# Router logits carried as eight more columns of two projections, and the router's beats regrouped, in a fused attention and mixture-of-experts kernel

## The chip, the cores and the metric

The kernel runs as one program on one core of a Trainium2 chip. The metric is the device time of one execution in microseconds (us). Three runs of the kernel before gave 1736.22, 1738.77 and 1740.03 us; their median, 1738.77 us, is the time that the change is held against. Five engines work side by side, each through its own instructions in order: PE multiplies matrices (PEld loads its weights), DVE, ACT and POOL work on vectors, SP issues transfers. An instruction that waits for a semaphore holds up everything behind it on its engine.

## The reference

The reference is two residual layers on an input of 2 x 2048 tokens of 256 features in f32. The first is a three-branch sparse attention. The second, which the change touches, is grouped causal attention followed by a top-2 mixture of 8 experts:

```python
h = _rmsnorm(x, ln1_w)
qkv = jnp.einsum('bsh,oh->bso', h, wqkv)
...
x = x + jnp.einsum('bso,ho->bsh', attn, wo)
h = _rmsnorm(x, ln2_w).reshape(-1, HID)
logits = jnp.einsum('th,eh->te', h, gate_w)
rprobs = jax.nn.softmax(logits.astype(jnp.float32), axis=-1)
topw, topi = jax.lax.top_k(rprobs, TOPK)
...
for e in range(E):
    g = jax.nn.silu(h @ w1.T) * (h @ w3.T)
    out = out + jnp.einsum('tf,hf->th', g, w2[e]) * wfull[:, e:e + 1]
```

The layer's input x is itself the layer norm of the first layer's output. A logit is therefore a linear function of two things that are each multiplied by a matrix earlier: the normed token (multiplied by wqkv) and the attention result (multiplied by wo), up to one factor per token, the root of the second rms norm.

## The kernel before

The 4096 tokens are 32 tiles of 128 partitions. The program is a row of stages: 1 to 4 are the first layer, 4 also turns the second layer's small weights; stage 6 projects queries, keys and values and computes the causal attention; stage 7 (lines 1780 to 2275) does the output projection, the second norm, the routing and the sorting of tokens; stage 8 runs the experts over 71 tiles of sorted tokens.

Stage 7 is written by hand as one function per engine (`route_sync`, `route_pool`, `route_pe`, `route_act`, `route_dve`), each a loop over **beats**. A beat deals with one group of G = 4 tiles, and there are NQ = 8 groups and LATE = NQ + 3 = 11 beats. For a group q, the work is, step by step:

- PE `turn_attended` (L1949) transposes the attention result, two tiles at a time; ACT `attended_out` (L2055) copies it out; PE `project` (L1958) multiplies it by wo, two tiles (8 recorded matmuls) at a time.
- ACT `normal` (L2068) computes the normed input of the group into `xl`, a buffer of four tiles; DVE `attended` (L2137) adds it to the projection, which gives the new state x2.
- PE `turn_h` (L1968) transposes x2, ACT `h_out` (L2061) copies it, and PE `logits` (L1983) multiplies it by the gate `gws`.
- ACT `squares` (L2076) sums the squares of x2; POOL `root2` (L1897, L1900) takes the inverse root.
- DVE `soften` (L2154 to 2157) scales the logits, ACT `exponential` (L2081) follows, DVE `records` (L2165) scales x2 into the records that are sent, DVE `choose` (L2171 to 2204) finds the two experts and their weights.
- PE `ranks` (L1995, L1996) counts the tokens before each token in its expert; DVE `settle` (L2210 to 2217) makes the row numbers `slots`; in beat 2 `spare_hot` (L2227) adds eight operations for one group.
- POOL `scatter` (L1910) sends each tile twice with an indirect DMA to its expert's queue: 8 issues a group, 64 in all, with `root2` of a later group between the two halves.

Beside this the 48 pieces of the experts' weights are loaded by SP through a ring of four buffers, transposed by PE (`turn_weights`, L2013, four matmuls a piece) and copied out by ACT (`weights_out`, L2096); `weights_in` spreads them over the beats in quarters, 4 a beat and 8 in the last three. Stage 8 starts when all 64 scatters have landed and its first loads from the queue are through.

In beat b of the kernel before, the groups lie far apart: the projections of group b, the turned state and logits and the squares of group b - 1, the softmax, choice, ranks and settling of group b - 2, the scatters of group b - 3. On ACT this order stands in the loop as

```python
for j in range(2):
    if beat < NQ:
        attended_out(2 * beat + j)
    if 1 <= beat <= NQ:
        h_out(2 * (beat - 1) + j)
    weights_out(ws[j * quarter:(j + 1) * quarter])
    ...
if 1 <= beat <= NQ:
    squares(beat - 1)
```

## Time and profile before

| | us |
|---|---|
| median of three runs | 1738.77 |
| profiled execution, its own time | 1730.77 |
| its span, first to last instruction | 1729.1 |
| start of stage 7 (first instruction of SP in it) | 1212.56 |
| end of the last scatter's issue | 1335.78 |
| first matmul of the experts | 1345.54 |
| mean granted clock of TensorE, share of full | 0.968 |

In the page, PE is busy for 94% of the span, DVE for 67%, ACT for 54% and POOL for 32%. These are averages over stages of different kinds: stage 6 takes some 950 us and stage 8 some 365 us, and PE fills both. Stage 7 lies between them and takes about 125 us. A timeline row gives the start, the time from the start of the first to the end of the last instruction of a run of equal ones, the engine, line and operation, and in brackets the idle time before it with the instruction that ended it. Successive operations of one engine overlap a little at their ends, so a row's duration is somewhat longer than the step to the next row.

### The profile page before, as it was taken

Reading aid. Unit: us, or ns where it says so; the run is one execution under the profiler, and the core shown is the slowest. Engines: PE = TensorE matmul, PEld = TensorE weight load, DVE = VectorE, ACT = ScalarE, POOL = GpSimd, SP = SyncE. Lnnn points to the kernel's source line nnn. Section 1 sums busy time; section 2 is a strip of 40 time slices with the busy share of each in tenths; the row PEclk is TensorE's granted clock in tenths of the full one; section 3 lists DMA queues with packets and bytes.
Section 4 is the critical chain, followed back from the end, with each engine's and each line's share of the span. In section 5 each row is a group of like instructions: output and inputs, shape, how many; then the busy total and the mean of one; then the engine's idle time right before and its main releaser. Section 6 shows DMA issues by size and latency. Waiting matters only on the chain. (4 is left out here: it accounts for less than half of the span.)

```text
span 1729.1 us, 29571 instructions
## 1 busy us (share of the span) xinstructions
PE 1624.7 (94%) x9040; PEld 807.7 (47%) x9040; DVE 1166.1 (67%) x3195; ACT 931.3 (54%) x2069; POOL 556.0 (32%) x842
## 2 busy tenths in 40 slices
PE   7899989899999999999999999998995899999996
PEld 3367655333333333334333343332884455565554
DVE  6722788899888888888888888870685344343342
ACT  6134544166676776676676766667573333333332
POOL 3530338163515003030030300000377344444443
PEclk9999999799999999999999999999895899999999
DMA  5000000311030300303003030000378677777774
GB/s 165 1 7 19 2 1 7 62 36 28 2 62 2 62 2 1 62 2 62 2 1 62 2 62 2 1 1 1 120 234 276 122 129 130 131 130 129 129 126 71
DMA packets 252195, 105.77 MB, mean 61 GB/s; under 512 B 208064, under 2 KB 247880, under 8 KB 252040
## 3 DMA queue, kind: packets, MB, share of 16 engines
q1 hardware_dynamic: 233296, 80.62, 22.0%
q0 software_dynamic: 13392, 18.49, 6.3%
q10 hardware_dynamic: 5352, 4.76, 0.8%
q8 instruction: 77, 1.26, 0.3%
q14 instruction: 78, 0.64, 0.1%
HBM read 30.88 MB, written 23.67 MB: 32 GB/s over the span
## 5 line engine op out<-in xcount | busy, mean ns | idle before, releaser
L1677 ACT ACTIVATE prob<-pS 128x512 f32<-128x512 f32 (+3 forms) x1280 | 582.3, 542 | 267.5 <-PE pS L1563 176.2
L1734 DVE TENSOR_REDUCE mx<-pM 128x1 f32<-128x512 f32 x768 | 501.6, 685 | 71.3 <-PE pM L1543 68.1
L1543 PE MATMUL pM<-KT,QT 96*128 96x512 bf16 (+3 forms) x1280 | 434.1, 356 | 16.5 <-DVE mx L1734 5.5
L1559 PE MATMUL pS<-QT,KT 99*128 99x512 bf16 (+3 forms) x1280 | 422.9, 352 | 6.8 <-ACT prob L1677 1.8
L2440 PE MATMUL bank<-w13T,QKV 128*128 x568 | 257.2, 596 | 15.4 <-ACT QKV L2467 15.4
L1730 DVE CUSTOM_DVE_ANT_0 junk<-pM,mask_row 128x128 bf16<-128x128 f32 (+3 forms) x512 | 239.9, 483 | 41.7 <-PE pM L1543 41.1
L1578 PE MATMUL pO<-prob,VV 128*32 128x512 f32 (+3 forms) x2560 | 267.8, 536 | 0.0
L1543 PEld LDWEIGHTS pM<-KT,QT 96*128 96x128 bf16 x1280 | 124.5, 98 | 208.5 <-DVE mx L1734 79.1
L1468 POOL CAST mpart<-mneg 128x16 bf16<-128x16 f32 x32 | 6.8, 213 | 653.9 <-DVE mneg L1742 653.9
L1559 PEld LDWEIGHTS pS<-QT,KT 99*128 99x128 bf16 x1280 | 123.6, 97 | 184.0 <-ACT prob L1677 140.2
L2500 DVE TENSOR_TENSOR QKV<-QKV,bank 128x512 f32<-128x512 f32 x71 | 48.8, 687 | 235.5 <-issue 200.2
L2421 POOL DMA_INDIRECT out_dram<-QKV x71 | 111.8, 1575 | 199.7 <-ACT QKV L2482 144.3
L2440 PEld LDWEIGHTS bank<-w13T,QKV 128*128 128x128 f32 x568 | 108.6, 191 | 123.5 <-issue 120.0
L2482 ACT ACTIVATE QKV<-bank,QKV 128x256 f32<-128x256 f32 x71 | 33.7, 474 | 206.2 <-DMA out_dram<-QKV 156.3
L2451 PE MATMUL bank<-w2T,QKV 128*128 x568 | 134.4, 379 | 2.4 <-DVE QKV L2514 2.4
L2451 PEld LDWEIGHTS bank<-w2T,QKV 128*128 128x128 f32 x568 | 107.8, 190 | 47.2 <-issue 36.2
L1578 PEld LDWEIGHTS pO<-prob,VV 128*32 128x32 f32 x2560 | 67.1, 109 | 130.4 <-ACT prob L1677 63.5
L1563 PE MATMUL pS<-mask_kq,identb 128*128 128x128 bf16 x512 | 112.3, 221 | 0.0
L2409 POOL COPY QKV<-QKV 128x512 uint16<-128x512 uint16 x71 | 81.4, 1146 | 18.1 <-issue 10.7
L1910 POOL DMA_INDIRECT queue<-QKV x64 | 65.1, 1018 | 20.9 <-issue 17.3
L2467 ACT COPY QKV<-QKV 128x512 uint16<-128x512 uint16 x71 | 53.5, 754 | 20.0 <-DMA QKV<-QKV 18.5
L1563 PEld LDWEIGHTS pS<-mask_kq,identb 128*128 128x128 bf16 x512 | 50.7, 99 | 28.6 <-issue 0.6
(356 smaller groups left out, 1947.3 us busy)
## 6 DMA issues: line engine op xcount, KB each, us to landing
raw<-in_ffn_w_dram SPq DMA_DIRECT2D x48, 256.0 KB, 4.0
QKV<-queue SPq DMA_DIRECT2D x71, 136.0 KB, 2.5
out_dram<-x ACTq DMA_DIRECT2D x8, 512.0 KB, 4.7
x<-_attn_hidden_states_dram SPq DMA_DIRECT2D x14, 256.0 KB, 5.5
QKV<-QKV SPq DMA_TRANSPOSE x142, 3.2
QT<-mrow SPq DMA_DIRECT2D x128, 3.0 KB
out_dram<-QKV POOLq DMA_INDIRECT x71, 3.9
wc_s<-in_attn_Wc_dram SPq DMA_DIRECT2D x1, 1024.0 KB, 8.1
```

Of the source, the lines that this page charges most:

```text
L1543: last = nc.tensor.matmul(pM[:, bank, 0:w], QT[0:ROWS, par, h, qt * P:(qt + 1) * P], KT[0:ROWS, par, 512 * part:512 * part + w], start=Tru ...
L1559: last = nc.tensor.matmul(pS[:, p % NSC, lo:512], KT[0:ROWS + 3, par, kt * P:(kt + 1) * P], QT[0:ROWS + 3, par, h, 512 * c + lo:512 * c + ...
L1563: last = nc.tensor.matmul(pS[:, p % NSC, lo:lo + P], identb[:, :], mask_kq[:, :], start=False, stop=True)
L1578: last = nc.tensor.matmul(pO[32 * h:32 * h + 32, lo:512], VV[:, gi % 2, kt, :], prob[:, n % RING, h, lo:512], start=(kt == 0), stop=(kt == ...
L1677: nc.scalar.activation(prob[:, n % RING, h, lo:512], pS[:, p % NSC, lo:512], ACT.Exp, scale=SCALE).then_inc(s.head_exp, 1)
L1730: nc.vector.tensor_tensor_reduce(junk[:, plan.count[item] % 2, 0:w], pM[:, plan.bank[item], 0:w], mask_row[:, 512 - w:512], 1.0, -3e38, AL ...
L1734: nc.vector.reduce_max(mx[:, h, qt, part:part + 1], pM[:, plan.bank[item], 0:w], AX.X).then_inc(s.unit_max, 1)
L1910: nc.gpsimd.indirect_dma_start(out=v.queue[:, :], out_offset=bass.IndirectOffsetOnAxis(ap=slots[:, t, a:a + 1], axis=0), in_=QKV[:, t, 0:R ...
L2409: nc.gpsimd.tensor_copy(xp[:, j % 2, :].rearrange("p (a n) -> p a n", a=2), apart(xq[:, j % R, 0:H], C)).then_inc(s.x_parts, 1)
L2421: nc.gpsimd.indirect_dma_start(out=v.out_rows[:, :], out_offset=bass.IndirectOffsetOnAxis(ap=tail[:, j % RT, E:E + 1], axis=0), in_=y[:, j ...
L2440: last = nc.tensor.matmul(pH[:, j % 2, a, :], xqT[:, j % 2, c * P:(c + 1) * P], w13T[:, c, bass.ds(e * (2 * FFN) + a * FFN, FFN)], start=( ...
L2451: last = nc.tensor.matmul(pY[:, j % 2, 0:H], gT[:, j % 2, f * P:(f + 1) * P], w2T[:, f, bass.ds(e * H, H)], start=(f == 0), stop=(f == FC ...
```

## The change

It computes the logits without transposing x2. The gate, times ln2_w and with its mean taken out, becomes eight more columns of the query-key-value weights (`wqkvT`, 392 columns), and wo times the gate becomes eight more columns of `woT` (264 columns). Stage 4 makes these columns: one more small transposed weight, four small matmuls (`output_gate`), a few DVE operations and two ACT copies. Stage 6's projection and its ACT copy get 8 columns wider, and `residual_norm` on POOL gets two more operations of 128 x 32. In stage 7 a small DVE operation, `routed`, scales the eight columns that stage 6 left in `QKV`, and `attended` adds 264 columns instead of 256, so that the logits come out of the same addition as x2. `turn_h`, `h_out` and `logits` are gone. The projections get three PSUM banks, one tile in each, where they had four half banks.

The beats are regrouped: squares and root move from the beat after a group's projections into the same beat, the softmax and choice from two beats behind to one, the scatters from three to two; ranks and settling stay two behind. LATE goes from 11 to 10, and the weights begin one beat earlier. ln2_w's row is loaded at the start of stage 7 instead of stage 6.

```diff
+                        for c in range(C):
+                            last = nc.tensor.matmul(pQK[:, 1, m * E:(m + 1) * E], raw[:, 3 + c, m * P:(m + 1) * P],
+                                                    v.gws[:, c, :], start=(c == 0), stop=(c == C - 1))
                     last.then_inc(s.wT_mm, 1)
 
                 for m in range(C):
...
+                    if t == FIRST + 7:
+                        output_gate()
...
+                    act.wait_ge(s.wT_mm, 8)
+                    nc.scalar.copy(v.woT[:, :, H:H + E], pQK[:, 1, 0:C * E].rearrange("p (c n) -> p c n", c=C)
                                    ).then_inc(s.wT_out, 1)
...
+                    nc.gpsimd.tensor_tensor(eps, rstd, vare[:, :], ALU.mult).then_inc(s.norm1, 1)
+                    pool.wait_ge(s.norm1, 5)
+                    nc.gpsimd.tensor_tensor(eps, eps, rms[:, :], ALU.mult).then_inc(s.norm1, 1)
+                    pool.wait_ge(s.norm1, 6)
...
-                            last = nc.tensor.matmul(pS[:, t % NSC, 0:QKVW], xT[:, i % 2, j, c, :], wqkvT[:, c, :],
+                            last = nc.tensor.matmul(pS[:, t % NSC, 0:QKVW + E], xT[:, i % 2, j, c, :], wqkvT[:, c, :],
...
-    LATE = NQ + 3
+    LATE = NQ + 2
     R = 4
+    SX = 3
...
         red = sb("red7", [P, 5, G], F32, ctx)
         top = sb("top7", [P, G, 8], F32, ctx)
...
 
         def weights_in(beat):
...
-                    root2(beat - 1)
-                if beat >= 3:
-                    scatter(beat - 3, 4, 4)
+            for beat in range(LATE):
+                if beat >= 2:
+                    scatter(beat - 2, 0, 4)
+                if beat < NQ:
+                    root2(beat)
+                if beat >= 2:
+                    scatter(beat - 2, 4, 4)
             pool.wait_ge(s.acc_in, 16 * NQ)
 
         def route_pe(pe):
...
                 pe.wait_ge(s.aT_out, i + 1)
-                if i >= 2:
-                    pe.wait_ge(s.x2, 2 * i - 2)
                 for j in range(2):
+                    t = 2 * i + j
+                    if t >= SX:
+                        pe.wait_ge(s.x2, t - SX + 1)
                     for c in range(C):
-                        last = nc.tensor.matmul(pX[:, 2 * (i % 2) + j, :], aT[:, i % 2, j, c, :], v.woT[:, c, :],
+                        last = nc.tensor.matmul(pX[:, t % SX, :], aT[:, i % 2, j, c, :], v.woT[:, c, :],
                                                 start=(c == 0), stop=(c == C - 1))
                     last.then_inc(s.proj, 1)
-
-            def turn_h(i):
-                pe.wait_ge(s.x2, 2 * i + 2)
...
                     if beat < NQ:
                         project(2 * beat + j)
-                    if 1 <= beat <= NQ:
-                        logits(2 * (beat - 1) + j)
                     if j == 0:
                         turn_weights(ws[2 * quarter:3 * quarter])
                 if beat == NQ + 1:
                     total()
-                if 2 <= beat <= NQ + 1:
+                if beat >= 2:
                     ranks(beat - 2)
                 turn_weights(ws[3 * quarter:])
-                if beat == 3:
+                if beat == 2:
                     spare_tokens()
 
         def route_act(act):
...
@@ -2098,32 +2089,33 @@
             for beat in range(LATE):
                 ws = list(weights_in(beat))
                 quarter = len(ws) // 4
-                if beat == NQ + 1:
+                if beat == NQ:
                     act.wait_ge(s.proj, T)
-                    act.wait_ge(s.logits, T // 2)
                     nc.scalar.activation(turned[:, :], ones[:, 0:1].to_broadcast([P, E * REC]), ACT.Copy,
                                          scale=0.0).then_inc(s.pad_zero, 1)
-                for j in range(2):
-                    if beat < NQ:
-                        attended_out(2 * beat + j)
-                    if 1 <= beat <= NQ:
-                        h_out(2 * (beat - 1) + j)
-                    weights_out(ws[j * quarter:(j + 1) * quarter])
-                    if j == 0 and 2 <= beat <= NQ + 1:
-                        exponential(beat - 2)
-                    if j == 0 and beat < NQ:
-                        normal(beat)
+                if beat < NQ:
+                    attended_out(2 * beat)
+                if beat == 0:
+                    normal(0)
+                weights_out(ws[0:quarter])
+                if beat < NQ:
+                    attended_out(2 * beat + 1)
+                weights_out(ws[quarter:2 * quarter])
+                if beat < NQ:
+                    squares(beat)
                 if 1 <= beat <= NQ:
-                    squares(beat - 1)
+                    exponential(beat - 1)
                 weights_out(ws[2 * quarter:3 * quarter])
+                if beat + 1 < NQ:
+                    normal(beat + 1)
                 if beat == LATE - 1:
                     act.wait_ge(s.pads_known, 2)
                     for e in range(1, E, 2):
                         row = act.value_load(v.pad_at[0:1, e:e + 1], min_val=0, max_val=E * CAP)
                         act.dma_start(v.queue[bass.ds(row, P), :], padr[:, e, :]).then_inc(s.padded, 16)
                 weights_out(ws[3 * quarter:])
-                if 2 <= beat <= NQ + 1:
-                    q = beat - 2
+                if 1 <= beat <= NQ:
+                    q = beat - 1
...
-                    dve.wait_ge(s.proj, t - t % 2 + 2)
-                    nc.vector.tensor_tensor(QKV[:, t, 0:H], xl[:, t % G, :], pX[:, t % G, :], ALU.add).then_inc(s.x2, 1)
+                    dve.wait_ge(s.routed, q + 1)
+                    dve.wait_ge(s.proj, t + 1)
+                    nc.vector.tensor_tensor(QKV[:, t, 0:H + E], xl[:, t % G, :], pX[:, t % SX, :], ALU.add).then_inc(s.x2, 1)
+
+            def routed(q):
+                four = slice(G * q, G * q + G)
+                if q >= 1:
+                    dve.wait_ge(s.x2, G * q)
+                nc.vector.tensor_tensor(xl[:, :, H:H + E], QKV[:, four, ROUTED:ROUTED + E], bc(v.norm1[:, 0, four]),
+                                        ALU.mult).then_inc(s.routed, 1)
 
             def residual(q):
                 four = slice(G * q, G * q + G)
...
@@ -2148,10 +2148,10 @@
             def soften(q):
                 four = slice(G * q, G * q + G)
                 dve.wait_ge(s.rstd2, q + 1)
-                dve.wait_ge(s.logits, 2 * q + 2)
+                dve.wait_ge(s.x2, G * q + G)
                 if q >= 1:
                     dve.wait_ge(s.ex, q)
...
                 dve.wait_ge(s.resid, q + 1)
+                if q == 0:
+                    dve.wait_ge(s.ln_in, 16)
...
 
             nc.vector.memset(prior[:, 0, :], 0.0).then_inc(s.prior0, 1)
-            dve.wait_ge(s.ln_in, 16)
-            for c in range(C):
-                nc.vector.tensor_scalar(gws[:, c, :], v.gwT[:, c, :], ln2c[:, c:c + 1], None,
-                                        ALU.mult).then_inc(s.gw_ready, 1)
+            routed(0)
             for beat in range(LATE):
-                if 2 <= beat <= NQ + 1:
-                    soften(beat - 2)
-                    records(beat - 2)
-                    choose(beat - 2)
-                if beat == 4:
+                if beat == 3:
                     spare_out()
                 if beat < NQ:
                     attended(beat)
-                if 2 <= beat <= NQ + 1:
+                if beat + 1 < NQ:
+                    routed(beat + 1)
+                if 1 <= beat <= NQ:
+                    soften(beat - 1)
+                    records(beat - 1)
+                if beat >= 2:
                     settle(beat - 2)
                 if beat == 2:
                     spare_hot()
+                if 1 <= beat <= NQ:
+                    choose(beat - 1)
                 if beat < NQ:
                     residual(beat)
             dve.wait_ge(s.total, 1)
```

**On ACT**, in the middle of stage 7, the kernel before has these rows in one beat (`turned` are the copies of `attended_out` and `h_out`, `w13T` those of the weights, L2081 the exponential, `xl` is written by `normal`, L2076 are the squares, L2128 sends token rows):

```order
L2055 COPY turned<-bank 128x512
L2061 COPY turned<-bank 128x512
L2096 COPY w13T<-bank 128x2x2x128
L2081 ACTIVATE wqkvT<-wqkvT 128x32
L2068 ACTIVATE xl<-x,norm 128x256 x4
L2055 COPY turned<-bank 128x512
L2061 COPY turned<-bank 128x512
L2096 COPY w13T<-bank 128x2x2x128
L2076 ACTIVATE wqkvT,QKV<-QKV 128x256 x4
L2096 COPY w13T<-bank 128x2x2x128 x2
L2128 DMA out_dram<-x 128x4x256
```

Nothing in this row of work waits for an addition of the same beat.

After the change a beat on ACT reads as follows; `w2T<-x,norm` is `normal`, whose buffer now lies in that tile:

```order
L2051 COPY turned<-bank 128x512
L2087 COPY w13T<-bank 128x2x2x128
L2051 COPY turned<-bank 128x512
L2087 COPY w13T<-bank 128x2x2x128
L2066 ACTIVATE wqkvT,QKV<-QKV 128x256 x4
L2071 ACTIVATE wqkvT<-wqkvT 128x32
L2087 COPY w13T<-bank 128x2x2x128
L2058 ACTIVATE w2T<-x,norm 128x256 x4
L2087 COPY w13T<-bank 128x2x2x128
L2120 DMA out_dram<-x 128x4x256
```

The squares of a group, which stood behind the copies of the next group's attention result, now stand ahead of them, and so does `normal`, which stood between the two copies.

**On DVE**, before, from the end of `choose` to the start of the next `soften` (L2137 the four additions, L2210 to 2217 settling, L2142 the residual):

```order
L2203 TENSOR_TENSOR wqkvT<-wqkvT,wts 128x32 x2
L2204 TENSOR_TENSOR QKV<-wqkvT 128x4x8
L2137 TENSOR_TENSOR QKV<-xl,bank 128x256 x4
L2210 SCALAR_TENSOR_TENSOR place<-iota,bank 128x32
L2214 TENSOR_TENSOR wqkvT<-wqkvT,place 128x64
L2216 TENSOR_REDUCE rowsf<-wqkvT 128x2x4
L2217 CAST QKV<-rowsf 128x4x2
L2142 TENSOR_TENSOR x<-x,QKV 128x1024
L2154 TENSOR_TENSOR wqkvT<-bank,QKV 128x32
```

The additions stand behind the whole of `choose`, and settling follows them at once.

After the change DVE runs, from the four additions (L2130) over `routed` (L2136), `soften`, `records` (L2166) and settling (L2211 to 2218) to the start of `choose`:

```order
L2130 TENSOR_TENSOR QKV<-w2T,bank 128x264 x4
L2136 TENSOR_TENSOR w2T<-QKV,norm 128x4x8
L2154 TENSOR_TENSOR wqkvT<-QKV 128x32
L2156 TENSOR_REDUCE red<-wqkvT 128x4
L2157 TENSOR_TENSOR wqkvT<-wqkvT,red 128x32
L2166 SCALAR_TENSOR_TENSOR QKV<-QKV,ln_b 128x256 x4
L2211 SCALAR_TENSOR_TENSOR place<-iota,bank 128x32
L2215 TENSOR_TENSOR wqkvT<-wqkvT,place 128x64
L2217 TENSOR_REDUCE rowsf<-wqkvT 128x2x4
L2218 CAST QKV<-rowsf 128x4x2
L2172 TENSOR_REDUCE red<-wqkvT 128x4
```

The additions lead the beat, and settling has moved ahead of `choose`, behind the softmax and the records of the group one later than its own.

## Rows read from the trace of the kernel before

**Rows 1.** Chain of waits, end of stage 7 (start us, us, what).
```profile
1334.82 2.44 DMA queue<-QKV
...
1345.54 12.70 PE bank L2440 x24
```

**Rows 2.** Timeline of POOL in stage 7 (start, duration, operation, idle before and releaser).
```profile
1237.80 1.13 POOL L1910 DMA_INDIRECT queue<-QKV  x1 [2.35 <-DVE QKV L2217]
...
1246.57 0.25 POOL L1897 TENSOR_SCALAR QKV<-QKV 128x4 f32<-128x4 f32 x1 [3.66 <-ACT wqkvT L2076]
...
1259.58 0.20 POOL L1897 TENSOR_SCALAR QKV<-QKV 128x4 f32<-128x4 f32 x1 [1.29 <-ACT wqkvT L2076]
...
1315.54 0.96 POOL L1910 DMA_INDIRECT queue<-QKV  x1 [0.30 <-issue]
...
1334.82 0.96 POOL L1910 DMA_INDIRECT queue<-QKV  x1 [0.30 <-issue]
```

**Rows 3.** Timeline of DVE in stage 7.
```profile
1219.53 0.75 DVE L2137 TENSOR_TENSOR QKV<-xl,bank 128x256 f32<-128x256 f32 x2 [0.97 <-PE bank L1958]
...
1237.34 2.18 DVE L2227 TENSOR_SCALAR w2T<-w2T,absent 128x128 f32<-128x128 f32 x8
...
1265.52 1.67 DVE L2165 SCALAR_TENSOR_TENSOR QKV<-QKV,ln_b 128x256 f32<-128x256 f32 x4
...
1272.88 0.18 DVE L2210 SCALAR_TENSOR_TENSOR place<-iota,bank 128x32 f32<-128x32 f32 x1
...
1273.61 0.17 DVE L2217 CAST QKV<-rowsf 128x8 int32<-128x8 f32 x1
```

**Rows 4.** Timeline of ACT, beat 7 of stage 7.
```profile
1286.65 0.23 ACT L2081 ACTIVATE wqkvT<-wqkvT 128x32 f32<-128x32 f32 x1 [2.47 <-DVE wqkvT L2157]
...
1286.79 2.06 ACT L2068 ACTIVATE xl<-x,norm 128x256 f32<-128x256 f32 x4
...
1288.75 0.56 ACT L2055 COPY turned<-bank 128x512 f32<-128x512 f32 x1
...
1290.17 0.42 ACT L2076 ACTIVATE wqkvT<-QKV 128x256 bf16<-128x256 f32 x1
...
1291.78 0.57 ACT L2096 COPY w13T<-bank 128x512 f32<-128x512 f32 x1
```

**Rows 5.** Timeline of PE in stage 7.
```profile
1235.96 0.60 PE L1949 MATMUL bank<-ident,QKV 128*128 128x128 f32 x4
...
1238.86 1.89 PE L1958 MATMUL bank<-woT,turned 128*128 128x256 f32 x8
...
1243.96 3.68 PE L1958 MATMUL bank<-woT,turned 128*128 128x256 f32 x8 [1.58 <-ACT turned L2055]
...
1250.94 1.09 PE L1949 MATMUL bank<-ident,QKV 128*128 128x128 f32 x4
...
1289.37 1.99 PE L1958 MATMUL bank<-woT,turned 128*128 128x256 f32 x8 [1.46 <-ACT turned L2055]
...
1298.49 1.69 PE L1983 MATMUL bank<-gws,turned 128*128 128x8 f32 x8 [1.45 <-issue]
```

**Rows 6.** Windows of 4 us: busy time of PE, PEld, DVE, ACT, POOL, granted clock, DMA.
```profile
1242.00:1246.00 4.00, 2.42 (x9) 1.83 (x8) 3.62 (x27) 4.00 (x13) 0.91 (x1) 0.76 0.55 157
...
1250.00:1254.00 4.00, 4.00 (x25) 4.00 (x25) 3.11 (x8) 1.40 (x3) 3.08 (x4) 0.61 0.93 275
...
1254.00:1258.00 4.00, 3.90 (x27) 3.60 (x25) 3.07 (x25) 4.00 (x10) 3.08 (x4) 0.96 0.79 236
...
1298.00:1302.00 4.00, 3.48 (x17) 3.45 (x18) 3.61 (x22) 3.13 (x12) 3.19 (x4) 0.58 0.89 315
```

**Rows 7.** Costliest groups of instructions of stage 7, lines of the turned state and logits.
```profile
L1983 PE MATMUL bank<-gws,turned 128*128 128x8 f32 x128 | 16.8, 258 | 1.6 <-issue 1.4
...
L1968 PE MATMUL bank<-ident,QKV 128*128 128x128 f32 x64 | 10.3, 286 | 0.2 <-DVE QKV L2137 0.2
```

**Rows 8.** Instructions of line L1511, the projection of stage 6.
```profile
L1511 PE MATMUL pS<-wqkvT,prob x128: 484/486/848, 264.6 to 320.2; 128*128 128x384 f32 x128
```

More of the change, by code:

```diff
@@ L852, in weight_rows @@
         def weight_rows(n):
-            return E if n == 5 else P
+            return E if n >= 5 else P
         with nc.Block() as block:
@@ L932, in turn_weight @@
                         pe.wait_ge(s.wT_out, n - 1)
-                    src = scaled[:, n, :] if n < 3 else raw[0:rows, n, :]
+                    src = scaled[:, n, :] if n < 3 else raw[:, n, :] if n < 5 else scaled[0:rows, n - 2, :]
                     for c in range(C):
@@ L936, in turn_weight, with output_gate @@
                                                    ident[0:rows, 0:rows])
+                    last.then_inc(s.wT_mm, 1)
+                def output_gate():
+                    pe.wait_ge(s.wT_out, 6)
+                    for m in range(C):
+                        for c in range(C):
+                            last = nc.tensor.matmul(pQK[:, 1, m * E:(m + 1) * E], raw[:, 3 + c, m * P:(m + 1) * P],
+                                                    v.gws[:, c, :], start=(c == 0), stop=(c == C - 1))
                     last.then_inc(s.wT_mm, 1)
@@ L1106, in stages_layer2 @@
     with ExitStack() as late:
-        ln2_b = sb("ln2_b", [P, H], F32, late)
-        woT, gwT = v.woT, v.gwT
+        woT = v.woT
         mv5 = sb("mv5", [P, T, 2], F32, late)
@@ L1346, in _ @@
             def _(sp):
-                sp.dma_start(v.ln2_b[:, :], u.ln2_w.partition_broadcast(P)).then_inc(f.small_in, 16)
                 sp.dma_start(cosb[:, :, :], u.cos_t.rearrange("(t p) n -> p t n", p=P)).then_inc(f.small_in, 16)
@@ L1815, in stage7 @@
         turned = sb("turned7", [P, E * REC], F32, ctx)
-        aT, hT = (turned[:, 4 * C * P * n:4 * C * P * (n + 1)].rearrange("p (i j c n) -> p i j c n", i=2, j=2, c=C)
-                  for n in range(2))
+        aT = turned[:, 0:4 * C * P].rearrange("p (i j c n) -> p i j c n", i=2, j=2, c=C)
         padr = turned[:, :].rearrange("p (e w) -> p e w", e=E)
-        ln2c = sb("ln2c", [P, C], F32, ctx)
-        gws = sb("gws", [P, C, E], F32, ctx)
         raw = sb("raw8", [P, R, 512], F32, ctx)
@@ L1933, in route_pool @@
             pool.wait_ge(s.ids_in, 2)
-            for beat in range(1, LATE):
-                if beat >= 3:
-                    scatter(beat - 3, 0, 4)
-                if beat <= NQ:
-                    root2(beat - 1)
-                if beat >= 3:
-                    scatter(beat - 3, 4, 4)
+            for beat in range(LATE):
[5 more added lines that the diff above has]
+                    scatter(beat - 2, 4, 4)
             pool.wait_ge(s.acc_in, 16 * NQ)
@@ L2029, in route_pe @@
                         turn_attended(2 * beat + j)
-                    if 1 <= beat <= NQ:
-                        turn_h(2 * (beat - 1) + j)
                     turn_weights(ws[j * quarter:(j + 1) * quarter])
@@ L2055, in attended_out @@
                 nc.scalar.copy(aT[:, i % 2], pA[:, :, :, :]).then_inc(s.aT_out, 1)
-            def h_out(i):
-                act.wait_ge(s.hT_mm, i + 1)
-                if i >= 2:
-                    act.wait_ge(s.logits, i - 1)
-                nc.scalar.copy(hT[:, i % 2], pH[:, :, :, :]).then_inc(s.hT_out, 1)
             def normal(q):
```

99 lines of the change are left out of this document (44 added, 55 removed).

## The prediction

> **What bounds the kernel now.** I read the chain of waits first. Through stage 7 it hops between PE, DVE, ACT and POOL, and it ends there with the last scatter and its landing, from which the experts follow within 10.7 us (1334.82 to 1345.54) [rows 1]. After that every step is PE in the experts, which the change leaves alone. So the question is how much earlier or later the last scatter goes out, and all else is small.
>
> The timeline of POOL comes next [rows 2]. The first scatter goes out at 1237.80, the last ends at 1334.82 + 0.96 = 1335.78. Without a gap, 16 scatters take 15 steps from 1315.54 to 1334.82, 1.285 us each. A root pair takes 1.52 us (1259.58 to the next scatter at 1261.10). A group of 8 scatters with a root pair is 8 x 1.285 + 1.52 = 11.8 us: that is POOL's pace, and six roots lie among the 64 scatters, so they need 64 x 1.285 + 6 x 1.52 = 91.4 us at least. They took 98.0; the idle times of 3.66 and 1.29 us before roots, where ACT's squares were late, are most of the difference. POOL is hence near the bound from the first scatter on, and two numbers decide: **when the first scatter goes, and whether each later group is ready within 11.8 us.**
>
> **What one beat takes after the change.** In the order of the change, ACT runs the four squares of a group behind the group's additions, then the exponential, a weights copy, `normal` of the next group, another weights copy, and only then the copy of the next attention result. The next projections need that copy, the next additions need those projections and `normal`. So a beat is one closed loop: ACT's row, then PE's, then the additions. Before, the squares belonged to the beat before, and no operation in ACT's row had to wait for its own beat's additions.
>
> ACT's part, by the steps from start to start: squares 1291.78 - 1290.17 = 1.61, exponential 0.14, `normal` 1288.75 - 1286.79 = 1.96, two weights copies and one attention copy at 0.57, 0.48 in a row [rows 4]: 1.61 + 0.14 + 0.48 + 1.96 + 0.48 + 0.57 = 5.2 us. PE's part: transposes of the second pair, a weights piece, two tiles, a weights piece, two tiles. Four transposes take 0.60, a pair of tiles 1.89, times 264/256 is 1.95 [rows 5]. Three times 0.60 and twice 1.95 is 5.7, less 0.15 for each of four overlaps is 5.1 us at 2.4 GHz. At 1.2 GHz the same are 1.09 and 3.68 x 264/256 = 3.80 [rows 5], so 10.9 - 0.6 = 10.3 us. The last addition is 0.4 (0.75 for two, [rows 3]), and the handovers between engines, which no row isolates, I put at 0.3 in all, between 0 and 1. A beat is 5.2 + 5.1 + 0.7 = **11.0 us** with PE at 2.4 GHz throughout, and 16.2 us with PE at 1.2 GHz throughout. The first is just under POOL's 11.8, the second far over it.
>
> **Which clock.** PE loses 16.8 us of logits and 10.3 us of transposes in this stage [rows 7]. This work lay in the places where PE would have waited. Without it a beat holds at full clock six groups of transposes at 0.45, two pairs of tiles at 1.8 and the ranks at 0.45, that is 6.8 us, and waits 4 to 5 us, most of it in a row during ACT's part. The trace shows what pauses do. A pause of 1.58 us ahead of 1243.96, which came behind matmuls of only 8 columns, was followed by a granted clock of 0.76 in the window 1242 to 1246 and the 3.68 us pair; the clock was 0.61 in 1250 to 1254 and 0.96 from 1254, after transposes without a break. A pause of 1.45 us ahead of 1298.49 gave 0.58. But one of 1.46 us ahead of 1289.37 cost nothing: that pair took 1.99 [rows 5, 6]. So of three pauses a third as long as the new ones two dropped the clock to 1.2 GHz, and I expect the longer ones to do it in every beat. The clock then returns within the burst. A weights piece, one transposed pair and one projection at the low level cost 0.49 + 0.49 + 1.85 = 2.8 us more, without the projection 1.0; I take 2.5, nearer the larger, since at 1243.96 the whole pair went by slowly. A beat is 13.5 us.
>
> The Trainium skill has a rule against this change: in TensorE: Matmul & The Clock Gate, section "HAM oscillation — how this bites in real kernels", a kernel whose bursts are shorter than the waits between them starts every burst at the low clock. By that rule all five beats that count below pay 2.5 us; by the rows, where one pause of three went unpunished, a third of them would fall back to 11.8, and the sum below would be 5 x 1.7 / 3, some 3 us, less.
>
> **The sum.** Beat 0 has no weights and its PE row is the old one up to its last addition, which ends at 1219.53 + 0.75 = 1220.3 [rows 3]. Then squares, `normal` and the copy, 1.61 + 1.96 + 0.57 + 0.1 = 4.2, to 1224.5; PE and the additions with the clock lost, 5.1 + 2.5 + 0.4 = 8.0, to 1232.5; ACT 5.3, to 1237.8; PE again 8.0, to 1245.8, the last addition of beat 2. DVE still has `routed` and the three small operations of `soften` (four of 0.24, the step between 1272.88 and 1273.61), the records 1.67, and settling 1273.61 + 0.17 - 1272.88 = 0.9 [rows 3]: 3.5 us more. **First scatter 1249.3, 11.5 us later than before**, although the groups stand a beat closer together.
>
> Groups 0 to 5 then follow the beat, five steps of 13.5, plus 1.2 of the eight operations in beat 2 (2.18, [rows 3]) that now lie ahead of `choose`: group 5 starts at 1249.3 + 67.5 + 1.2 = 1318.0. Beats 8 and 9 have no projections; POOL's 11.8 and eight weights pieces a beat remain, 12 us each; the last eight scatters are 10.3. The last ends at 1318.0 + 24 + 10.3 = 1352.3, against 1335.78: **16.5 us more.** What follows it is the same. The weights start a beat earlier and have longer beats, so they don't end last.
>
> The rest: stage 6's 128 matmuls are 2% wider, of 0.34 a step (two thirds of 0.486, they overlap), some 0.9 us in all [rows 8], beside rotations on DVE and POOL; if that cover were gone, 0.9. Two more operations on POOL in stage 6 and stage 4's additions lie beside PE; I give all of these 0.5, between 0 and 2. ln2_w's load was never waited for, 0.
>
> The sum is +17: 1730.77 + 17 = 1747.8 us against the profiled execution's own time. The median of the runs lies 8 us above that one, and I carry that over: 1738.77 + 17 = **1755.8 us**. A measurement of this kernel tells about 0.2%, 3.5 us, from no change.
>
> **Rivals.**
> (1) *The clock holds.* The waits stay too short or PE's runs too dense, beats go at POOL's 11.8. First scatter 1224.5 + 5.5 + 5.3 + 5.5 + 3.5 = 1244.3, then 91.4 of POOL: 1335.7, and 0.5 elsewhere: 1739 us, at most 1742. For it speaks 1289.37, against it 1243.96 and 1298.49 [rows 5].
> (2) *The clock stays down.* Beats of 16.2: first scatter 1224.5 + 10.7 + 5.3 + 10.7 + 3.5 = 1254.7, the last ends at 1254.7 + 81 + 24 + 10.3 = 1370.0, +34: 1773 us. Against it: the clock came back after 1250 to 1254 [rows 6] in transposes alone.
> (3) *Faster.* ACT's row hides beside PE, a beat of the start takes PE's own 6.8 us, and POOL runs without the gaps that it had. First scatter 1220.3 + 2 x 6.8 + 3.5 = 1237.4, the last ends 91.4 later at 1328.8, -7: 1732 us. It decides at a first scatter before 1335.8 - 91.4 = 1244.4 and no gap behind it. For it speaks that 27 us of PE work go; against it, that squares and `normal` both wait for the additions, so nothing of ACT's 5.2 can start early.
>
> **How the numbers follow.** The forecast, pauses that cost the clock in most beats, has 0.74; within it the loss of 1.0 to 2.8 a beat spans +9 to +19, and longer slow stretches reach to +27. Rival 1 has 0.12, mostly as no measurable change; rival 2 0.08; rival 3 0.06. The range 1742 to 1766 leaves out rivals 2 and 3 and little more. Faster 0.06, same 0.10, slower 0.84.
>
> **What would show it.** The first scatter near 1249 on the old scale; scatters of groups 1 to 5 in steps above 12 us with POOL waiting for the slots; ACT waiting for the last addition before its squares in each beat; PE waiting for ACT's copy of the attention result, with granted clocks under 0.8 in windows of stage 7 where they were 1.00. A first scatter before 1244 with POOL busy through would make the prediction wrong, as would steps of 11.8 with the clock at 1.00.

## The result, and the profile after

The changed kernel takes 1753.32 us, the median of four runs (1750.83 to 1757.62), against 1737.87 us for the kernel before (four runs). The ratio is 1.0093, with a 95% interval of 1.0070 to 1.0115: slower by 15.5 us. The forecast was 17 us slower, 1755.8 us in a range of 1742 to 1766.

The profiled executions stand 20.6 us apart (spans of 1749.7 and 1729.1), 5 us more than the medians: the one before took 1730.77, 7.1 us below its median, the one after 1751.40, 1.9 us below. Of the 20.6, 18.3 us lie in stage 7 up to the first expert matmul, 0.9 in stages 4 and 6, and 0.4 come back behind the first expert matmul. Another 1.9 lie ahead of stage 4, in code that the change does not touch; in the ten kernels of this study that share these stages, stage 7 starts anywhere between 1214.6 and 1221.0, so a shift of 2 us can't be told from none. All times below that are called relative count from the first instruction of POOL in stage 7.

| relative us in stage 7 | before | forecast | after |
|---|---|---|---|
| first scatter | 25.2 | 36.7 | 35.7 |
| step from group 0 to group 1 | 15.7 | 14.7 | 18.0 |
| the next four steps, mean | 12.6 | 13.5 | 13.6 |
| the last two steps | 11.8, 10.4 | 12, 12 | 12.5, 10.9 |
| end of the last scatter | 123.2 | 139.7 | 141.6 |
| first expert matmul | 133.0 | | 151.2 |

The groups of instructions of stage 7 after the change (1212 to 1370; columns: line, engine, operation, names, shapes, count, busy us and mean ns, then the idle time ahead of them and who ended it):

```profile
L1934 POOL DMA_INDIRECT queue<-QKV x64 | 68.3, 1067 | 42.7 <-DVE QKV L2218 24.9 <-issue 17.8
L1983 PE MATMUL bank<-woT,turned 128*128 128x264 f32 x128 | 40.2, 471 | 0.0
...
L1973 PE MATMUL bank<-ident,QKV 128*128 128x128 f32 x64 | 13.7, 354 | 16.5 <-ACT turned L2051 15.5 <-PEq L1369 1.1
L2130 DVE TENSOR_TENSOR QKV<-w2T,bank 128x264 f32<-128x264 f32 x32 | 13.7, 429 | 34.2 <-PE bank L1983 34.2
...
L2066 ACT ACTIVATE wqkvT<-QKV 128x256 bf16<-128x256 f32 x32 | 12.9, 404 | 40.0 <-DVE QKV L2130 40.0
```

These rows are the closed loop. ACT's squares wait 40.0 us for DVE's additions, the additions 34.2 us for PE's projections, PE's transposes 15.5 us for ACT's copies, and nearly all of each wait has one releaser. The projections (L1983) waited for nothing, so the three banks did not hold them up. In the kernel before, the squares waited for nothing, the additions 9.7 us, and the transposes 0.9 us for ACT:

```profile
L2076 ACT ACTIVATE wqkvT<-QKV 128x256 bf16<-128x256 f32 x32 | 13.0, 418 | 0.0
L2137 DVE TENSOR_TENSOR QKV<-xl,bank 128x256 f32<-128x256 f32 x32 | 11.5, 414 | 9.7 <-PE bank L1958 9.7
L1949 PE MATMUL bank<-ident,QKV 128*128 128x128 f32 x64 | 11.3, 306 | 2.0 <-PEq L1344 1.1 <-ACT turned L2055 0.9
```

The logits and the transposes of x2 [rows 7] are gone, 27 us of PE work, and the time went up.

POOL's timeline, the first scatters of groups 0, 1 and 2, and the last scatter of all:

```profile
1250.99 1.13 POOL L1934 DMA_INDIRECT queue<-QKV  x1 [13.44 <-DVE QKV L2218]
...
1268.99 0.96 POOL L1934 DMA_INDIRECT queue<-QKV  x1 [5.81 <-DVE QKV L2218]
...
1282.03 0.96 POOL L1934 DMA_INDIRECT queue<-QKV  x1 [0.79 <-DVE QKV L2218]
...
1355.94 0.96 POOL L1934 DMA_INDIRECT queue<-QKV  x1 [0.30 <-issue]
```

POOL waits for the places (L2218) ahead of each of the groups 0 to 5, where it was near its own pace before [rows 2]. One beat on ACT, from the squares to the next group's first attention copy:

```profile
1278.01 0.42 ACT L2066 ACTIVATE wqkvT<-QKV 128x256 bf16<-128x256 f32 x1 [5.11 <-DVE QKV L2130]
...
1279.62 0.21 ACT L2071 ACTIVATE wqkvT<-wqkvT 128x32 f32<-128x32 f32 x1
1279.73 0.56 ACT L2087 COPY w13T<-bank 128x512 f32<-128x512 f32 x1
1280.20 2.08 ACT L2058 ACTIVATE w2T<-x,norm 128x256 f32<-128x256 f32 x4
1282.18 0.56 ACT L2087 COPY w13T<-bank 128x512 f32<-128x512 f32 x1
1282.65 0.58 ACT L2051 COPY turned<-bank 128x512 f32<-128x512 f32 x1
```

From 1278.01 to the end at 1283.23 ACT takes 5.2 us without a gap. PE then goes on in the same beat:

```profile
1283.28 1.12 PE L1973 MATMUL bank<-ident,QKV 128*128 128x128 f32 x4 [2.21 <-ACT turned L2051]
1284.19 1.06 PE L2013 MATMUL bank<-ident,raw 128*128 128x128 f32 x4
1285.04 3.46 PE L1983 MATMUL bank<-woT,turned 128*128 128x264 f32 x8
1288.34 0.60 PE L2013 MATMUL bank<-ident,raw 128*128 128x128 f32 x4
1288.77 1.95 PE L1983 MATMUL bank<-woT,turned 128*128 128x264 f32 x8
```

The first three rows run at about half the speed of the last two; the granted clock of these stretches says why (columns: stretch, length, busy time and count of each engine, PEclk, DMA share, GB/s):

```profile
1282.00:1286.00 4.00, 2.72 (x11) 2.52 (x12) 3.56 (x26) 2.88 (x6) 3.05 (x4) 0.50 0.62 197
1286.00:1290.00 4.00, 4.00 (x17) 3.25 (x16) 1.64 (x4) 0.00 (x0) 3.65 (x4) 0.74 0.43 136
1290.00:1294.00 4.00, 2.23 (x18) 1.93 (x17) 3.40 (x12) 2.68 (x11) 3.08 (x4) 1.00 0.71 225
```

0.50 is the level of 1.2 GHz. The next squares start at 1291.32, 13.31 us after those of 1278.01.

### The profile page after: what moved, and what is told of

It reads as the page before. It is cut to its first block and busy times, and to the rows that moved or that the text cites. A ratio compares the mean times of both kernels' runs of the same rounds, so it can differ in the third digit from the quotient of the medians.

```text
span 1749.7 us, 29177 instructions
## 1 busy us (share of the span) xinstructions
PE 1616.8 (92%) x8858; PEld 797.7 (46%) x8858; DVE 1170.2 (67%) x3205; ACT 924.4 (53%) x2055; POOL 558.9 (32%) x844
## 5 line engine op out<-in xcount | busy, mean ns | idle before, releaser
L1570 PE MATMUL pM<-KT,QT 96*128 96x512 bf16 (+3 forms) x1280 | 433.8, 356 | 15.5 <-DVE mx L1761 5.8
L2410 POOL COPY QKV<-QKV 128x512 uint16<-128x512 uint16 x71 | 82.1, 1157 | 17.5 <-issue 10.2
L2468 ACT COPY QKV<-QKV 128x512 uint16<-128x512 uint16 x71 | 53.5, 753 | 19.7 <-DMA QKV<-QKV 18.5
```

The source lines that it names most:

```text
L1570: last = nc.tensor.matmul(pM[:, bank, 0:w], QT[0:ROWS, par, h, qt * P:(qt + 1) * P], KT[0:ROWS, par, 512 * part:512 * part + w], start=Tru ...
L2410: nc.gpsimd.tensor_copy(xp[:, j % 2, :].rearrange("p (a n) -> p a n", a=2), apart(xq[:, j % R, 0:H], C)).then_inc(s.x_parts, 1)
```

## Experiments

Nine kernels were run. e1 to e3 and e5 are the change with one thing altered, e4 takes the whole regrouping back, and the others put costs together or go further. "Steps" are those between the first scatters of successive groups. Each ratio is to runs of the kernel before taken beside that experiment (medians of 1736.63 to 1738.08 us); a difference to the change is one between medians that were not taken side by side.

**e1, the clock kept up.** Idle transposes of the identity fill PE's waits, 14 and 16 in a beat:

```diff
+            def keep_warm(beat, n):
+                pe.wait_ge(s.x2, G * beat - SX + 1)
+                for _ in range(n):
+                    nc.tensor.transpose(pX[:, G * beat % SX, 0:P], ident[:, :], ident[:, :])
...
                         turn_attended(2 * beat + j)
+                        if 1 <= beat and j == 0:
+                            keep_warm(beat, 14)
                     turn_weights(ws[j * quarter:(j + 1) * quarter])
+                    if 1 <= beat < NQ and j == 0:
+                        keep_warm(beat, 16)
```

> In the changed kernel, PE transposes the identity 14 times behind the first transposed pair of a beat and 16 times behind its first weights piece, into a projection bank that the next projection overwrites; the results are used by nothing. Theory (closed loop, and its pauses cost the clock): the granted clock in stage 7 is near 1.00 through beats 1 to 7, the pairs of tiles take 1.95 us, steps between scatter groups fall from 13.0-14.5 to 11.8-12.3, the first scatter goes 3 to 5 us earlier; the kernel is 8 to 15 us faster than the change. Rival (the loop's waits alone, the clock is hidden behind ACT): steps and time as in the change within 3 us. Rival (extra work on PE only delays): slower than the change.

Measured: 1749.96 us, ratio 1.0079 (1.0053 to 1.0105), 3.4 us below the change. That is far from the 8 to 15 expected and hardly more than the 3 us that the first rival allowed, and the runs of the two kernels overlap; the rows have to decide. ACT's timeline, first squares of three beats (e1's L2075 is the change's L2066):

```profile
1264.52 0.42 ACT L2075 ACTIVATE wqkvT<-QKV 128x256 bf16<-128x256 f32 x1 [3.93 <-DVE QKV L2139]
...
1275.49 0.42 ACT L2075 ACTIVATE wqkvT<-QKV 128x256 bf16<-128x256 f32 x1 [3.93 <-DVE QKV L2139]
...
1286.46 0.42 ACT L2075 ACTIVATE wqkvT<-QKV 128x256 bf16<-128x256 f32 x1 [3.93 <-DVE QKV L2139]
```

The beat is 10.97 us, twice. The same 76 us of stage 7 (24 to 100 relative) had this granted clock, in the change and then in e1:

```profile
1239.34:1315.34 76.00, 55.01 (x258) 47.21 (x259) 54.02 (x253) 37.57 (x101) 45.59 (x46) 0.73 0.56 176
```

```profile
1239.01:1315.01 76.00, 63.96 (x422) 58.13 (x420) 54.54 (x252) 36.54 (x103) 47.18 (x49) 0.91 0.61 189
```

So the loop without the clock loss is 11.0 us and the loss is 13.3 - 11.0 = 2.3 us in that beat. The first rival, that the clock's loss is hidden behind ACT, is out. The size of the gain was a miss, for two reasons. POOL becomes the bound: the steps fall only to 12.2 to 12.6. And behind the spare tokens the fill stands in the way at half clock, so that the first step grows from 18.0 to 21.0. The last scatter ends 3.4 us earlier than after the change.

**e2, the spare tokens' products moved** from the end of PE's beat 2 behind the first projections of beat 3:

```diff
                     if j == 0:
+                        if beat == 3:
+                            spare_tokens()
                         turn_weights(ws[2 * quarter:3 * quarter])
...
-                if beat == 2:
-                    spare_tokens()
```

> In the changed kernel, the sixteen small matmuls that find spare tokens move on PE from the end of beat 2, where PE waits 5.6 us for eight DVE operations, to behind the first projections of beat 3. Theory: the first step between scatter groups falls from 18.0 to 13.5 us and the kernel is 3 to 5 us faster than the change; the other steps stay at 13.0 to 14.5. Rival (the first step is long for DVE's eight operations themselves): within 2 us of the change.

Measured: 1753.68 us, ratio 1.0089 (1.0067 to 1.0111), no gain. The first step falls from 18.0 to 16.8 us, not to 13.5, and the next three are 0.2 to 0.6 us longer than after the change, so that the last scatter ends only 0.4 us earlier. PE now begins that beat without the wait of 5.6 us, but both pairs of projections in it run slowly (3.67 and 3.07 us instead of 1.95), and DVE's additions stand behind an operation (L2233) that waits 0.92 us for the products between them. Moved alone, the products are worth nothing.

**e3, the input operations (`normal`) taken out of the loop,** back behind the first attention copy of their own beat:

```diff
-                if beat == 0:
-                    normal(0)
+                if beat < NQ:
+                    normal(beat)
...
-                if beat + 1 < NQ:
-                    normal(beat + 1)
```

> In the changed kernel, the normed input of a group is computed on ACT behind the first attention copy of its own beat, as in the kernel before, and no longer ahead of it. Theory (ACT's row, 5.2 us, is in series with PE's): a beat loses 1.96 us and part of the clock's loss, steps between scatter groups fall to 11.8 us, where POOL sets them; first scatter 4 to 6 us earlier; 10 to 15 us faster than the change. Rival (PE at the low clock sets the beat whatever ACT does): steps above 13, within 4 us of the change.

Measured: 1743.61 us (ten runs), ratio 1.0046 (1.0030 to 1.0062), 9.7 us below the change, just short of the 10 to 15 expected. The first scatter comes at 30.8 relative and the steps from group 1 to group 6 are 12.1 to 12.5 us, though the granted clock in the same 76 us is only 0.83. A shorter loop pays twice: its waits are shorter, and PE falls to the low level for less of the time. The first step stays at 17.9.

**e4, the columns alone.** The eight columns, `routed` and the three banks stay; LATE, the weights' beats, the spare tokens' beat and the orders of POOL, ACT and DVE are those of the kernel before:

```diff
-    LATE = NQ + 2
+    LATE = NQ + 3
...
-                if beat < NQ:
-                    root2(beat)
+                if beat <= NQ:
+                    root2(beat - 1)
...
-                if beat < NQ:
-                    squares(beat)
+                if 1 <= beat <= NQ:
+                    squares(beat - 1)
```

> The logits as columns of the two projections as in the change, but the beats of the kernel before: squares, root, softmax and choice one beat later again, 11 beats, weights as before, spare tokens in beat 3. Theory (the regrouping costs, the columns don't): the first scatter 22 to 25 us after the stage's start as before, steps of 11.8, stage 7 between 6 us shorter than before and as before; the kernel between 1731 and 1740 us. Rival (the columns cost: PE's pauses without the turned state drop the clock in any order, or three whole banks bind): 1745 us or more.

Measured: 1737.36 us (ten runs), ratio 1.0009 (0.9996 to 1.0022): the same as before. In the old order of the beats the columns neither cost nor gain, so the loss comes with the regrouping, of which late settling (e5) is a part. The rival was half right: without the turned state, and with PE waiting 11.8 us for the three banks, the granted clock did drop, to 0.77 over the same 76 us (0.89 before, 0.73 after the change). But no time is lost by it, since here the squares wait for nothing, as before. So in these kernels the low clock costs time only where PE stands in the closed loop. What the 27 us of PE work could have given does not appear, since POOL takes its turn:

```profile
1249.79 0.20 POOL L1921 TENSOR_SCALAR QKV<-QKV 128x4 f32<-128x4 f32 x1 [3.25 <-ACT wqkvT L2066]
```

The root waits for the squares of the beat before as in [rows 2] (3.66 us), and the first two steps are 15.8 us, the next four 11.7 to 12.3.

**e5, settling early.** The rank products stand between the two pairs of projections, and settling between the second and third addition:

```diff
                     if j == 0:
+                        if beat >= 2:
+                            ranks(beat - 2)
                         turn_weights(ws[2 * quarter:3 * quarter])
-                if beat >= 2:
-                    ranks(beat - 2)
...
-                    attended(beat)
+                    attended(beat, 0, 2)
+                if beat >= 2:
+                    settle(beat - 2)
+                if beat < NQ:
+                    attended(beat, 2, 2)
```

> The changed kernel with the place of the settling alone undone: the rank products stand between the two pairs of projections instead of behind them, and settling stands between the second and the third addition instead of behind all four additions, the softmax and the records. Nothing of the loop squares, input, copy, projections, additions is touched. My theory (the loop sets the steps, the late settling only shifts the first scatter): the first scatter comes 4 to 5 us earlier, near 31 us from the start of stage 7 instead of 35.7, the steps between groups stay at 13 to 14.5 us, and the time is 4 to 5 us below the changed kernel, near 1749 us. Rival A (settling late is what holds the scatters up in every beat): the steps fall to 12.2 us and the time by 10 us, to 1743. Rival B (POOL takes the slots late anyway, or the products hold PE up): no gain, 1753.

Measured: 1748.24 us, ratio 1.0076 (1.0050 to 1.0101), 5.1 us below the change. First scatter at 30.9, the first step 17.9 and the next four 13.2 to 14.3, as in the change. The theory holds: late settling shifts the first scatter and leaves the steps alone.

**e6, `normal` as in e3, and the spare tokens late,** their DVE operations behind the choice of beat 2, their products as in e2.

```diff
                 if beat >= 2:
                     settle(beat - 2)
+                if 1 <= beat <= NQ:
+                    choose(beat - 1)
                 if beat == 2:
                     spare_hot()
-                if 1 <= beat <= NQ:
-                    choose(beat - 1)
```

> The changed kernel with two things moved: the four input operations of a group stand again behind the first attention copy of their own beat, as in e3, and the work on the spare tokens is moved out of the way of the beats: its eight DVE operations behind the choice of beat 2, its sixteen PE products behind the first pair of projections of beat 3. e3 still had a first step of 17.9 us, in which PE waited 5.6 us for these eight operations and then ran at half clock. My theory: the first step falls from 17.9 to 12.5 to 13.5 us, all else is as in e3; 4 to 5 us below e3, near 1739 us, still not below the kernel before, since the first scatter is at 30.8 us against 25.2. Rival (the step is long because of the records and settling of the first beat, whatever the spare tokens do): the step stays above 16 us and the time at 1743.

Measured: 1742.86 us, ratio 1.0053 (1.0033 to 1.0072), as e3. A miss: the first step was 18.5, as the rival had it, though not for the rival's reason. DVE's timeline in beat 3 names a third wait, the operation that reads the products, which still stood ahead of the additions:

```profile
1256.30 0.23 DVE L2231 TENSOR_SCALAR absent<-bank,self_f 128x8 f32<-128x8 f32 x1 [2.26 <-PE bank L2021]
```

**e7, e5 and e6 together,** with that operation moved behind the settling (the edit against e6, without that of e5):

```diff
-                if beat == 3:
-                    spare_out()
                 if beat < NQ:
                     attended(beat, 0, 2)
                 if beat >= 2:
                     settle(beat - 2)
+                if beat == 3:
+                    spare_out()
```

> e6 and e5 together: input behind the first copy, spare tokens late, rank products between the two pairs of projections and settling between the second and third addition. If the costs are separate terms, they add: first scatter at 25 to 26 us from the start of stage 7 (e3: 30.8, less 5), steps of 12.1 us, the last scatter ends near 119 to 120 us against 123.2 before, and the time is near 1735 us, 3 us or 0.2% below the kernel before. Rival (POOL's sends or DVE become the bound and eat it up): last scatter at 123 or later, 1738 us or above.

Measured: 1733.84 us (twelve runs), ratio 0.9992 (0.9978 to 1.0007), 19.5 us below the change and level with the kernel before. First scatter at 27.4, first step 13.7, second 15.2, then 11.8 to 12.2, last scatter's end at 124.1. The last scatter was expected at 119 to 120: the eight operations (2.22 us) now hold up the additions of beat 3, and PE's products follow slowly (2.99 us; 1.87 in the kernel before).

**e8, e7 with the spare tokens spread,** two of the eight operations a beat in beats 2 to 5, the products in beat 6 (DVE's edit against e7):

```diff
                 if beat >= 2:
                     settle(beat - 2)
-                if beat == 3:
+                if beat == 2:
+                    spare_hot()
+                if beat == 6:
                     spare_out()
...
-                if beat == 2:
-                    spare_hot()
+                if 2 <= beat <= 5:
+                    spare_part(2 * (beat - 2), 2)
```

> e7 with the spare tokens' work spread: the three small operations behind the settling of group 0, the eight long ones two a beat in beats 2 to 5, the sixteen products in beat 6. In e7 the first two steps were still 13.7 and 15.2 us: the eight operations held up the additions of beat 3 by 2.7 us, PE waited for the result of the products and ran its next projections at half clock. My theory: both steps fall to 12.2 us, 4 to 5 us in all, the last scatter ends near 119.5 us from the start of stage 7, and the time is near 1729 us, 0.3 to 0.5% below the kernel before. Rival (the steps are long because POOL waits for the squares, whatever the spare tokens do): no gain over e7, 1734.

Measured: 1734.35 us (eleven runs), ratio 0.9987 (0.9976 to 0.9998). The first two steps are 12.9 and 12.4, and the last scatter ends at 121.1, against 124.1 in e7 and 123.2 in the kernel before; the granted clock over the 76 us is 0.90. POOL is now busy from group to group; the first scatters of group 1 follow those of group 0 without a wait:

```profile
1259.28 0.96 POOL L1934 DMA_INDIRECT queue<-QKV  x1 [0.30 <-issue]
1260.54 0.97 POOL L1934 DMA_INDIRECT queue<-QKV  x1 [0.30 <-issue]
```

The steps fell nearly as expected, but the 5 us do not show in the medians of e7 and e8; of the profiled executions, e8's took 3.6 us less (1735.80 and 1739.44, the latter among the slowest of e7's twelve runs). Against the kernel before e8 is 0.13% faster, at the edge of what can be told.

**e9, everything of a group in one beat:** e8 with softmax, records and choice in the beat of their own additions, settling and scatters one beat behind them, the root behind two scatters. Of the edit, DVE's order:

```diff
                 if beat < NQ:
                     residual(beat)
+                    soften(beat)
+                    records(beat)
+                    choose(beat)
```

> e8 with softmax, records and choice moved into the beat of the additions of their own group, behind the residual, the rank products, settling and scatters one beat behind them, the root after two scatters of the group before. Loop by the durations seen: additions to root 3.2 us, softmax 0.6, records 1.7, choice 4.4, additions and settling 2.2, in all 12.1, against POOL's 11.8. The first scatter should go at 18 to 19 us from the start of stage 7 instead of 25 to 27, the steps should be 12.2 to 13 us, the last scatter ends at 115 to 118, and the time is 1724 to 1728 us. Rival (the loop through POOL's root closes on itself, since the root waits behind scatters and the scatters wait for the choice that needs the root): steps of 14 us or more, last scatter at 127, 1737 us or above.

Measured: 1753.27 us, ratio 1.0088 (1.0074 to 1.0101). The first scatter came at 20.6, where 18 to 19 was expected, but the steps are 13.7 to 14.1 and the last ones 17.5 and 14.1. POOL's timeline, then DVE's:

```profile
1269.16 0.96 POOL L1934 DMA_INDIRECT queue<-QKV  x1 [1.65 <-DVE QKV L2216]
1270.43 1.74 POOL L1934 DMA_INDIRECT queue<-QKV  x1 [0.30 <-issue]
1272.24 0.20 POOL L1921 TENSOR_SCALAR QKV<-QKV 128x4 f32<-128x4 f32 x1
```

```profile
1273.59 0.19 DVE L2152 TENSOR_TENSOR wqkvT<-QKV 128x32 f32<-128x32 f32 x1 [2.26 <-POOL QKV L1924]
```

The rival was right: the root waits behind two scatters, the softmax for the root, the scatters for the choice. A loop of my estimate of 12.1 is 13.8, since additions and settling took 3.1 us instead of 2.2, the root 3.6 instead of 3.2, and two of the spare operations (0.5) had been left out. It is the fault of the change over again, with POOL in the loop. The scatters are not all of it: the last one ends at 131.7, 10.6 us later than in e8, but the first expert matmul comes 15.4 us behind it, and 9.5 us behind it in e8. The chain that ended last goes through the loads of the weights there, to 1352.62, and not through the scatters.

## Why the prediction was right

**The closed loop.** It said that squares and `normal` of a group stand between its additions and the next group's copies, so that a beat is ACT plus PE plus DVE in a row. The wait rows above show it, e3 takes one link out and gets 9.7 us back, and e4, where the old order stands, loses nothing. e5 gets 5.1 us back without touching the loop: that is the settling behind the records, which the prediction had in its 3.5 us ahead of the first scatter. ACT's 5.2 us were exact.

**The two beat lengths.** 11.0 us at full clock: e1 measured 10.97. With the loss 13.5: the beats between squares at 1278.01, 1291.32 and 1304.80 are 13.3 and 13.5. These are the middle ones: the two between the first three squares were 11.3 and 12.7, the one with the spare tokens 18.1, and the last 14.7. The loss of 2.5 a beat was near the largest seen. In the beat shown it is 3.46 - 1.95 for the projections and some 0.5 each for a transposed pair and a piece, 2.5 in all; in the beats whose PE rows start at 1227.20 and 1270.30 it is 1.5 and 2.1.

**Every beat, or a third of them.** Three pauses of the trace before gave two of three; after the change each of the eight beats with projections shows rows at the low level, transposes of 1.06 to 1.12 us or projections of 3.47. The Trainium skill, TensorE: Matmul & The Clock Gate, section "HAM oscillation — how this bites in real kernels", describes a kernel whose bursts of matmuls are shorter than the waits between them and start at the low clock every time. What the trace shows agrees with the outcome told there, but not with its condition. In the beat shown, PE waits 1.77 and 2.21 us and then works for 8.7 us without a wait, and the prediction's own beat, 6.8 us of work and 4 to 5 of waiting, did not meet it either. So it happened in every beat, as forecast, but not because this was the page's case, and the rows give no rule either. In the beat at 1239.55 the first transposes were fast (0.66 us) and only the projections behind them slow (3.47). In e8 a wait of 2.60 us ahead of 1251.79 was followed by transposes of 1.11 us, and one of 2.60 us ahead of 1262.84 by transposes of 0.66 and projections of 1.95.

One reading of [rows 5] was off: the clock of 0.61 in 1250 to 1254 did not follow the pause ahead of 1243.96. PE worked on from there without a break, and this stood right ahead of the slow transposes of 1250.94:

```profile
1249.20 1.87 PE L2021 MATMUL bank<-self_f,w2T 128*128 128x1 f32 x16
```

These are the sixteen products for the spare tokens, at full level. So the kernel before had a fall of the clock behind them without any pause.

**The sum.** By its steps against the profile: first scatter 1.1 us early; first step 3.3 over; the next four 0.25 over; the last two and the last group 0.6 under. 139.7 was forecast, 141.6 measured. That the median came within 2.5 us of the 1755.8 is in part luck. The profiled executions moved by 20.6 us, 3.6 more than the 17 forecast, and the 8 us that the prediction carried over from the profiled execution to the median were 1.9 after the change.

**What failed** is one term, the 1.2 us for the eight operations of the spare tokens "that now lie ahead of `choose`": it measured 18.0 - 13.5 = 4.5 us. It followed DVE's queue alone. PE's timeline of the change shows what stood there too:

```profile
1252.77 3.58 PE L2021 MATMUL bank<-self_f,w2T 128*128 128x1 f32 x16 [5.60 <-DVE w2T L2228]
1256.20 1.09 PE L1973 MATMUL bank<-ident,QKV 128*128 128x128 f32 x4
```

PE's products wait for those operations, the transposes of beat 3 stand behind the products, and after a wait of 5.60 us all of it, up to the first projections, runs at the low level. The step became 18.0 instead of 14.7 us. Smaller misses the other way took back half of it: the first beats were shorter than forecast, so that the first scatter came 1.1 us early, and the last two steps and the last group took 0.6 less. The 0.5 for stages 4 and 6 was 0.9. The fourth of the four later steps was 14.5, since the eight weights pieces a beat begin in beat 7, where there are still projections, not in beat 8 as the prediction had it.

**The rivals.** That the clock holds (steps of POOL's 11.8) is refuted by the 0.73 and by steps of 13 us and more; e1 shows what it would have been. That it stays down would need 16.2 us a beat, 13.3 were measured. That ACT's row hides beside PE needs no wait ahead of the squares, and there are 40 us of it.

## To carry over

In a pipeline written by hand, write down for each beat the chain from an addition to the next beat's addition through every engine; an operation moved into that chain adds its full length to every beat for as long as the chain is the longest thing in the beat, however idle its engine is on average. Work taken off an engine that fills its waits with it can cost as well as save: the logits had filled PE's waits, and without them PE ran projections at half clock, in e4 (0.77) nearly as much as in the change (0.73). That cost nothing in e4, where POOL set the pace, and some 2.3 us a beat where PE stood in the closed loop. And when a producer moves, look at the queue of its consumer on the other engine, at what stands behind the consumer there, before the move is priced.

## Unexpected

Busy time says little about PE here. Between 1286 and 1290 PE is busy for 4.00 of 4.00 us at a clock of 0.74; in e3 it is busy for less of the 76 us than in the kernel after (54.4 against 55.0) and does more groups in them. Sixteen products of one column each took 3.58 us behind the long wait, and the transposes behind them still ran at the low level (1.09 us). Before the change the same products took 1.87 us without a wait ahead of them, and the transposes behind them ran at the low level too. Whether the wait or the products matter here was not tried.

Single scatters take up to 1.8 us instead of 0.96, before (1.77 at 1273.98), after (1.84 at 1257.52) and in the experiments, as the 1.74 shown of e9, and once 2.15 in e8; the mean is 1.07 us after and 1.02 before. What makes them long was not tried.

In stage 7 the costs nearly add. Against the last scatter's end after the change, 141.6 relative, e3 stands at 130.5, e5 at 136.6 and e2 at 141.2: 11.1, 4.9 and 0.4, together 16.4 us. With all of them, and the spare tokens' DVE operations moved as well, e7 stands at 124.1, 17.5 earlier.
